# The layer norm's factor and offset from single-tensor instructions with per-partition scalars

### What does this kernel compute?

```python
def _layernorm(x, axis=-1, eps=1e-05):
    m = jnp.mean(x, axis=axis, keepdims=True)
    v = jnp.var(x, axis=axis, keepdims=True)
    return (x - m) / jnp.sqrt(v + eps)

# x: (2, 2048, 512), 16 heads of 128, 4 key/value heads
x = x + lightning_attention(_layernorm(x), wq, wk, wv, wo)   # linear attention with decay, rotary q and k
x = x + ffn(_layernorm(x), ...)                              # 4-bit weights, LoRA, ReLU, hidden size 2048
return x
```

### What was edited?

The reciprocal stays one instruction for the group. The products of the Newton step, which took two tensors each, become instructions with one tensor and one or two scalars, each scalar a column of one value per partition; such a scalar serves one chunk, so a pair takes two instructions. The multiplication by -0.5 and the addition of 1.5 are one instruction with constants over both columns. A pair takes eight instructions where it took five, a single chunk five as before.

```diff
-    counts = {"statistics": lambda i: 2 * len(LN_GROUPS[i]), "scale": lambda i: 4}
+    counts = {"statistics": lambda i: 2 * len(LN_GROUPS[i]), "scale": lambda i: 2 + 2 * len(LN_GROUPS[i])}
@@ norm_scale
-            cols = slice(group[0], group[-1] + 1)
-            ve, std, r0, t0, t1, rstd, nmr = (t[:, cols] for t in (ln_ve, ln_std, ln_r0, ln_t0, ln_t1, ln_rstd, ln_nmr))
+            cols, count = slice(group[0], group[-1] + 1), len(group)
             dve.wait_ge(std_ready, i + 1)
-            dve.reciprocal(r0, std).then_inc(ln_chain, 1)
+            dve.reciprocal(ln_r0[:, cols], ln_std[:, cols]).then_inc(ln_chain, 1)
             dve.wait_ge(ln_chain, base + 1)
-            dve.scalar_tensor_tensor(t0, ve, -0.5, r0, ALU.mult, ALU.mult).then_inc(ln_chain, 1)
-            dve.wait_ge(ln_chain, base + 2)
-            dve.tensor_tensor(t1, t0, r0, ALU.mult).then_inc(ln_chain, 1)
-            dve.wait_ge(ln_chain, base + 3)
-            dve.scalar_tensor_tensor(rstd, t1, 1.5, r0, ALU.add, ALU.mult).then_inc(ln_chain, 1)
-            dve.wait_ge(ln_chain, base + 4)
-            dve.scalar_tensor_tensor(nmr, ln_mv[:, cols, 0], -1.0, rstd, ALU.mult, ALU.mult).then_inc(ln_ready, 1)
+            for n in group:
+                r0 = ln_r0[:, n:n + 1]
+                dve.tensor_scalar(ln_t1[:, n:n + 1], ln_ve[:, n:n + 1], r0, r0, ALU.mult, ALU.mult).then_inc(ln_chain, 1)
+            dve.wait_ge(ln_chain, base + 1 + count)
+            dve.tensor_scalar(ln_t0[:, cols], ln_t1[:, cols], -0.5, 1.5, ALU.mult, ALU.add).then_inc(ln_chain, 1)
+            dve.wait_ge(ln_chain, base + 2 + count)
+            for n in group:
+                dve.tensor_scalar(ln_rstd[:, n:n + 1], ln_t0[:, n:n + 1], ln_r0[:, n:n + 1], None, ALU.mult)\
+                   .then_inc(ln_chain, 1)
+            dve.wait_ge(ln_chain, base + 2 + 2 * count)
+            for n in group:
+                ins = dve.tensor_scalar(ln_nmr[:, n:n + 1], ln_mv[:, n, 0:1], ln_rstd[:, n:n + 1], -1.0,
+                                        ALU.mult, ALU.mult)
+            ins.then_inc(ln_ready, 1)
```

### Where does the old version spend its time?

How to read it: one execution, slowest core, us unless ns; L and a number is a source line. 1 busy time by engine, 2 the same in 40 slices (tenths; PEclk the granted TensorE clock), 3 DMA queues, 4 the chain that set the end, 5 groups by cost and what they waited for, 6 DMA issues and landing times.

```text
span 402.8 us, 5154 instructions; the slowest of 8 cores (397.2 to 402.8 us)
## 1 busy us (share of the span) xinstructions
PE 370.3 (92%) x1734; PEld 298.3 (74%) x1734; DVE 304.2 (76%) x497; ACT 183.1 (45%) x319; POOL 239.9 (60%) x186
## 2 busy tenths in 40 slices
PE   5688997999999998889799999879998999999996
PEld 3677886978778777678688887667786777777785
DVE  4888789788887777779889898686979868656422
ACT  3345554355367668663444444523544333313120
POOL 1735675967777738655434553354329979877650
PEclk9599998999999999999999999989999999999999
DMA  7981000001001113260303004056117998757102
GB/s 193 321 288 54 0 2 0 1 2 52 2 0 42 64 52 104 56 232 2 104 25 133 26 5 130 11 155 171 53 44 163 167 250 175 183 170 186 47 0 104
DMA packets 21802, 37.96 MB, mean 94 GB/s; under 512 B 3120, under 2 KB 3888, under 8 KB 21776
## 3 DMA queue, kind: packets, MB, share of 16 engines
q1 hardware_dynamic: 21776, 37.64, 34.6%
HBM read 36.58 MB, written 1.05 MB: 93 GB/s over the span
## 4 chain that ended last, share of the span: by engine, by line
PE 42%; DVE 34%; ACT 7%; issue 6%; POOL 6%; DMA 3%; SPq 1%; DVEq 0%; ACTq 0%; POOLq 0%
PE bank_st L185 8%; DVE states L919 8%; PE bank_st L187 7%; PE bank_st L186 7%; DVE arena_r L904 4%; DMA w_ring<-in_w_attn 3%; POOL arena L1378 3%; PE bank_tr L185 2%; POOL arena L1360 2%; DVE arena_r L969 2%; PE bank_tr L187 2%; PE bank_tr L186 2%; DVE arena L952 2%; ACT arena_r L1203 2%; DVE arena_r L964 2%
## 5 line engine op out<-in xcount | busy, mean ns | idle before, releaser
L1354 POOL TENSOR_TENSOR w_ring_r<-w_ring,w_ring_r 128x512 fp32r<-128x512 f32 x70 | 97.4, 1403 | 77.3 <-ACT w_ring_r L1141 75.9
L1378 POOL TENSOR_TENSOR arena<-arena,k_decay 128x512 f32<-128x512 f32 (+3 forms) x52 | 54.0, 1062 | 11.4 <-PE bank_st L187 8.5
L1141 ACT CAST w_ring_r<-w_ring 128x512 fp32r<-128x512 f32 x70 | 42.2, 619 | 28.1 <-DVE w_ring L997 25.1
L1360 POOL TENSOR_TENSOR arena<-arena,rot 128x384 f32<-128x384 f32 (+1 forms) x16 | 27.6, 1726 | 31.0 <-DVE rot L891 31.0
L1174 ACT CAST arena_r<-arena 128x1024 fp32r<-128x1024 f32 (+6 forms) x30 | 26.0, 866 | 25.7 <-POOL arena L1378 25.4
L185 PE MATMUL bank_st<-xt_own_r,w_ring_r 128*128 128x512 f32 (+1 forms) x96 | 35.8, 373 | 1.7 <-issue 1.5
L904 DVE TENSOR_TENSOR arena_r<-arena,arena_r 128x1024 fp32r<-128x1024 f32 (+6 forms) x30 | 35.1, 1173 | 2.0 <-ACT arena_r L1174 1.9
L919 DVE SCALAR_TENSOR_TENSOR states<-states,block_decay 128x128 f32<-128x128 f32 x48 | 34.9, 786 | 0.0
L1405 POOL TENSOR_TENSOR kt_own_r<-kt_own,kt_own_r 128x512 fp32r<-128x512 f32 x16 | 26.3, 1645 | 14.0 <-DVE kt_own_r L1008 14.0
L186 PE MATMUL bank_st<-xt_own_r,w_ring_r 128*128 128x512 f32 (+1 forms) x96 | 34.0, 354 | 0.0
L187 PE MATMUL bank_st<-xt_own_r,w_ring_r 128*128 128x512 f32 (+1 forms) x96 | 33.9, 353 | 0.0
(11 more groups left out here) (163 smaller groups left out, 1027.3 us busy)
## 6 DMA issues: line engine op xcount, KB each, us to landing
w_ring<-in_w_attn SPq DMA_DIRECT2D x40, 256.0 KB, 4.5
arena<-in_w_ffn SPq DMA_DIRECT2D x32, 256.0 KB, 4.8
w_ring<-in_w_scale SPq DMA_DIRECT2D x64, 128.0 KB, 4.5
arena<-in_x SPq DMA_DIRECT2D x5, 512.0 KB, 8.8
x_own<-in_x SPq DMA_DIRECT2D x2, 512.0 KB, 12.3
arena<-in_c_q_decay SPq DMA_DIRECT2D x4, 256.0 KB, 4.6
arena<-in_c_mask SPq DMA_DIRECT2D x4, 256.0 KB, 4.1
arena<-in_lora SPq DMA_DIRECT2D x10, 96.0 KB, 2.8
```

Of the source, the lines that this page charges most:

```text
L1141: act.copy(w_hi(p), w_full(p)).then_inc(w_hi_ready, 1)
L1354: pool.tensor_tensor(w_lo(p), w_full(p), w_hi(p).bitcast(F32), ALU.subtract).then_inc(w_lo_pool, 1)
L1360: pool.tensor_tensor(k, k, rot_b(n)[:, c0:W], ALU.add).then_inc(k_added, 1)
L1378: ins = pool.tensor_tensor(dst[:, heads, :], v, dec, ALU.mult)
```

### What were the times without the change?

| | before |
|---|---|
| time, median of 3 runs | 404.66 us |
| profiled execution, its time | 404.66 us |
| its span, slowest core (fastest core) | 402.8 us (397.2 us) |
| TensorE busy | 370.3 us (92%) |
| VectorE busy | 304.2 us (76%), 497 instructions |
| GpSimd busy | 239.9 us (60%), 186 instructions |
| ScalarE busy | 183.1 us (45%) |
| TensorE busy between 60 and 120 us | 57.20 of 60.00 us |

### What was predicted before the run?

TensorE was taken as nearly full in this stage, the start as mostly bound by loads. Gains of 1.5, 1 and 0.9 us minus 0.3 us made about 3.1 us: 401.6 us, range 398.8 to 404.4.

### What happened to the run time?

Run time went down by 1.1%.

The kernel takes 400.52 us (median of 4 runs) where it took 404.9 us on the same chip (4 runs too; the 404.66 us further up are the median of three of them): a ratio of 0.9885, 95% interval 0.9855 to 0.9915, or 4.4 us less. The forecast was 401.6 us, in a range of 398.8 to 404.4, with a chance of 0.70 for faster by over 0.3%, which is what came. In the profiled execution the slowest core's span is 398.8 us (before 402.8), the fastest core's 393.8 (397.2).

The account below looks back on a forecast made before the run.

Parts of the forecast that it names:

- The steps wait for GpSimd on a second read path: VectorE's small two-tensor column steps wait for GpSimd; around 60 us three take 2.98 us together instead of 0.5.
- Scalars per partition don't take that path: In the scaling on VectorE, single-column instructions with one tensor input should not wait for GpSimd.
- the rival was that all eight instructions queue: Scalar operands use the shared path, three more 0.8 us waits near 60 us, about 407 us; slower by over 0.3%: 0.09.
- The step over two columns keeps a wait of about 0.4 us: The one step still covering two columns with constants, formed like line 829, keeps one wait of about 0.4 us.
- A blocked pair falls from 3.3 to 1.6 us: A pair's scaling on VectorE that meets GpSimd falls from about 3.3 to 1.6 us.
- An unblocked pair grows by 0.3 us: Three more instructions at an estimated 0.1 us each lengthen an unblocked pair; 0.3 us subtracted from the gain.
- 1.5 us of the wait and 1 us of the clock near 60 us: Gains counted from TensorE's 1.60 us wait at 67.12 and the following 6 us at granted clock 0.72.
- 0.9 us for the smaller waits and the start: Gain of 0.9 us from smaller waits near 22 and 112 us and the start, mostly bound by loads.

### Why was the prediction right, and which terms were off?

The main cause: on VectorE, tiny instructions with two tensor inputs in SBUF waited for GpSimd's instructions of about 1.0 to 1.5 us, up to three times in one scaling (the steps from a chunk's variance to its factor and offset). With one tensor and scalars they don't wait, a pair of chunks that met GpSimd in three steps takes 1.66 us instead of 3.35, and TensorE gets its operands earlier in the first stage. With the pairs alone put back to the old instructions the ratio to before was 0.9950, with the change whole 0.9885. From the sixth chunk's key rotation (a VectorE step, once in each chunk) to the last chunk's, the median of the eight cores was 87.2 us before, 83.7 after, 83.7 again when only the single chunks were put back, and 88.3 when only the pairs were, 87.2 on the three cores whose TensorE kept its clock.

- *The steps wait for GpSimd on a second read path.* Right. With only the last two steps of a pair given two tensors again, each ended within 0.02 us of GpSimd's instruction, after 0.96 and 1.22 us, and about 2 us of the gain were lost although a pair had two instructions fewer. The Trainium skill says the same in "SBUF — State Buffer", section "🔬 SBUF: two separate sides": one shared port pair, locked by whichever starts first, GpSimd or a VectorE instruction with two SBUF inputs, for the whole instruction. The traces agree: a step on one value per partition took 1.24 us beside a GpSimd instruction of 1.26 us that began 0.03 us earlier.
- *Scalars per partition don't take that path; the rival was that all eight instructions queue.* The rival did not come true: the 20 steps with two such scalars took 0.263 to 0.275 us, GpSimd busy or not, those with one 0.201 to 0.216.
- *The step over two columns keeps a wait of about 0.4 us.* Nearly: 0.32 to 0.33 us in four pairs, 1.04 in one, 0.17 where GpSimd was idle. The Trainium skill, "VectorE: DVE Perf Modes", section "Mode 2×_2P — use both read ports for one tensor", has a one-input instruction read its tensor through both ports. That fits these waits, and that the same step on one column took 0.15 us; splitting it by columns in the pairs wasn't tried.
- *A blocked pair falls from 3.3 to 1.6 us.* Right for the pair near 60 us: 3.35 to 1.66. The first pair, near 22 us, which before met GpSimd in two steps, went from 2.26 to 2.39 us, since its two-column step waited 1.04.
- *An unblocked pair grows by 0.3 us.* Too small: 0.85 to 1.50 us. A step with scalars per partition takes 0.21 (one) or 0.27 us (two) where the old one took 0.16, and the second of a pair adds 0.13 to 0.18 us more. With the pairs alone put back, the sixth chunk's key rotation came 0.9 us earlier than with the whole change, but 0.4 of these were there before any pair; from the first chunk's to the sixth chunk's rotation the median core lost 0.9 us by the change. The 0.3 us subtracted should have been 0.5 to 1.
- *1.5 us of the wait and 1 us of the clock near 60 us.* The path was right: the scaling held ScalarE's normalization, whose wait for the offset fell from 3.12 to 1.42 us, and through its rounding the low part for TensorE. The 1.5 us came out, but not as put, which is luck: the wait of 1.60 us fell only to 0.79, a wait of 0.44 us just before it went altogether, and the rest shows in no wait. From the sixth to the eighth chunk's key rotation the median core took 15.6 us before and 14.1 after. The clock counted only on some cores: before it fell on two of eight (0.93 from 57 to 80 us, 1.00 on the other six; 17.1 and 17.0 us from the sixth to the eighth chunk), after on none. These two were the slowest cores of that execution, so the term still counted for the time.
- *0.9 us for the smaller waits and the start.* This is the term that was mis-sized. The start alone gave about 1 us: with the single chunks put back, TensorE's first query product, which ends the first stage, came at 143.0 us instead of 142.0. And from the eighth chunk to the last the median core gained 2.0 us (71.6 to 69.6), for which the forecast had no more than what the start left of its 0.9: it read the core of the page before, which had lost its clock and waited only 0.15 us near 83 us. On the six cores that kept their clock that wait was 0.45 to 0.47 us, and one near 117 us about 0.4; after, TensorE has no wait of 0.15 us or more in that stretch. These waits are about half of the 2.0 us; the other half was not traced.

Together 3.1 us were forecast and 4.4 measured, so the sum came closer than its terms. That the length of the scaling on VectorE is enough to lose the gain, with no two-tensor step put back, was shown by filling it with statistics that nobody reads: the ratio was 1.0015, with the pair near 60 us at 3.91 us. Near 60 us VectorE stood idle for ScalarE's rounding before its low part (0.36 us before, 0.18 after), so there the path through ScalarE ended last; for the other places VectorE's own order and ScalarE's path were not separated.

The change left a larger step of the same kind: the low part of the decayed values, 1024 columns with two tensor inputs, takes 2.04 us where GpSimd began 0.06 us earlier and 1.21 us where it starts first. TensorE's wait of 0.79 us near 65 us ends with it.

### What carries over to other kernels?

When an instruction on a few elements takes as long as another engine's instruction on 512, look at where the two end: equal ends point to a wait of one for the other, and then the form of its operands matters more than the number of instructions. Give such steps one tensor and scalars per partition where they are on the critical path and GpSimd is busy beside them; where it is idle they cost more (here 0.65 us for a pair). And read the terms of a sum from several cores: the slowest core may have one large loss that hides small ones.

### What did the runs show of the hardware?

- A VectorE step with two tensor inputs waited for GpSimd even on one value per partition: 1.24 us, ending with GpSimd's, where it took 0.16 us alone.
- On 1024 columns such a step took 2.04 us behind a GpSimd instruction and 1.21 us where it began first; there GpSimd's next instruction, on 512 columns, took 2.21 us and elsewhere 1.29.
- A VectorE step on one column with constants took 0.15 us, with one scalar per partition 0.21, with two 0.27; none of these waited for GpSimd.
- A one-input step on two columns with constants did wait for GpSimd (0.32 to 1.04 us instead of 0.17), while a reciprocal on two columns took 0.15 to 0.17 us in the same stretches.
- After the same 1.60 us wait of TensorE at the same place, the granted clock fell to the lower of its two levels (0.50, that is 1.2 GHz) on one, two, three and five of the eight cores in four programs; after 0.79 us, in two programs, it fell on none.
